# A ConvNeXt block and a 3x3 convolution: transposes back from the convolution layout by pairs of channels, and other PSUM banks in the last stage

**Profile.** One profiled execution on the slowest core, in us unless ns is written; L12 is line 12 of the kernel. 1 busy time (PEld: TensorE's weight loads), 2 busy tenths in 40 slices (PEclk: granted clock), 3 DMA queues, 4 the chain that ended last, 5 costly groups with the idle time before them and its releaser, 6 DMA issues.

```text
span 1029.5 us, 22791 instructions
## 1 busy us (share of the span) xinstructions
PE 966.0 (94%) x6342; PEld 693.0 (67%) x6342; DVE 812.9 (79%) x1477; ACT 764.0 (74%) x1379; POOL 415.1 (40%) x357
## 2 busy tenths in 40 slices
PE   5899999999999378999999999999999985999998
PEld 4688888888888266666666666666666633777775
DVE  5678888888888577888888888888888685777876
ACT  3688888888887366799888888899888832666664
POOL 2567777777777145333323333333323110111110
PEclk9899999999999776999999999999999997999999
DMA  7566666666663392555555555555553244899995
GB/s 188 148 206 204 198 192 194 199 194 199 198 199 124 104 248 70 175 165 170 167 169 173 165 162 160 162 173 170 165 172 109 81 141 147 278 294 293 296 297 177
DMA packets 110260, 188.47 MB, mean 183 GB/s; under 512 B 17357, under 2 KB 104036, under 8 KB 107268
## 3 DMA queue, kind: packets, MB, share of 16 engines
q1 hardware_dynamic: 99988, 173.55, 57.2%
q10 hardware_dynamic: 10240, 14.53, 4.7%
HBM read 129.77 MB, written 58.25 MB: 183 GB/s over the span
## 4 chain that ended last, share of the span: by engine, by line
PE 87%; DMA 4%; DVE 4%; ACT 2%; issue 1%; SPq 1%; POOL 1%; ACTq 0%; DVEq 0%; POOLq 0%
PE psum L664 35%; PE psum L740 23%; PE psum L682 7%; PE psum L730 6%; PE psum L731 6%; PE psum L732 6%; PE psum L636 4%; DMA arena<-lines_a 1%; DMA arena_r<-y_scratch 1%; ACT arena L858 1%; DMA arena_r<-stats_scratch 1%; DMA z_scratch<-arena 1%; DVE arena L1082 0%; POOL arena_r L568 0%; DMA lines_a<-arena 0%
## 5 line engine op out<-in xcount | busy, mean ns | idle before, releaser
L664 PE MATMUL psum<-arena_r 112*128 112x464 f32 x1536 | 382.5, 391 | 10.0 <-DVE arena_r L995 6.0
L664 PEld LDWEIGHTS psum<-arena_r 112*128 112x128 f32 x1536 | 277.6, 191 | 56.6 <-issue 9.5
L740 PE MATMUL psum<-arena,w2s 128*96 128x448 f32 x672 | 268.1, 544 | 2.8 <-DVE w2s L1107 2.8
L891 ACT ACTIVATE arena<-psum,b1g 128x448 f32<-128x448 f32 x336 | 202.1, 630 | 61.0 <-PE psum L732 61.0
L568 POOL TENSOR_TENSOR arena_r<-arena,arena_r 96x448 fp32r<-96x448 f32 x112 | 136.6, 1220 | 266.2 <-DVE arena_r L1068 234.6
L740 PEld LDWEIGHTS psum<-arena,w2s 128*96 128x96 f32 x672 | 110.3, 164 | 120.4 <-issue 113.2
L730 PE MATMUL psum<-arena_r,w1h 96*128 96x448 f32 x336 | 153.5, 457 | 15.6 <-POOL arena_r L568 15.6
L800 ACT ACTIVATE arena<-psum,bias_a 64x112 f32<-64x112 f32 (+1 forms) x288 | 107.6, 407 | 64.0 <-PE psum L664 51.1
L557 POOL TENSOR_TENSOR arena<-arena 128x448 f32<-128x448 f32 x96 | 110.5, 1151 | 98.3 <-DVE arena L1023 98.3
L788 ACT ACTIVATE arena_r<-psum 112x448 fp32r<-112x448 f32 x192 | 93.4, 542 | 65.1 <-PE psum L636 61.6
L858 ACT ACTIVATE arena<-arena 128x1792 bf16<-128x1792 f32 (+1 forms) x91 | 136.8, 1503 | 2.7
(11 more groups left out here) (100 smaller groups left out, 1082.2 us busy)
## 6 DMA issues: line engine op xcount, KB each, us to landing
arena<-in_x_dram SPq DMA_DIRECT2D x95, 224.0 KB, 5.1
arena<-lines_a SPq DMA_DIRECT2D x46, 448.0 KB
arena<-z_scratch SPq DMA_DIRECT2D x87, 224.0 KB, 4.6
y_scratch<-arena SPq DMA_DIRECT2D x96, 196.0 KB, 4.8
arena<-in_x_dram SPq DMA_DIRECT2D x112, 168.0 KB, 2.6
z_scratch<-arena SPq DMA_DIRECT2D x112, 168.0 KB, 2.0
arena_r<-y_scratch SPq DMA_DIRECT2D x98, 168.0 KB, 2.6
arena_r<-stats_scratch SPq DMA_DIRECT2D x98, 168.0 KB, 3.1
```

Of the source, the lines that this page charges most:

```text
L664: mm = nc.tensor.matmul(p_conv[s % 2][:, 0:NCOL], w[:, p, s, TW * k:TW * k + TW], v[:, p, s, slot0 + k:slot0 + k + JP, :].rearrange("p j i ...
L740: mm = nc.tensor.matmul(p_o[k][0:C, 0:CH], w2s[:, p, m, :], hid[p][:, m, CH * t:CH * t + CH], start=(m == 0), stop=(m == MT - 1))
L891: nc.scalar.activation(hid[p][:, m, CH * t:CH * t + CH], p_h[m][:, 0:CH], ACT.Gelu, bias=b1g[:, m:m + 1]).then_inc(gelu_done, 1)
```

**Starting point.**

- median of 3 runs: 1029.27 us (1028.33 to 1031.36)
- the profiled execution's own time: 1031.37 us
- its span in the profile: 1029.5 us
- TensorE matmuls busy: 966.0 us, 94% of the span
- TensorE weight loads busy: 693.0 us, 67%
- VectorE busy: 812.9 us, 79%
- ScalarE busy: 764.0 us, 74%
- GpSimd busy: 415.1 us, 40%
- chain that ended last: PE 87%, DMA 4%, DVE 4%, ACT 2%
- mean granted TensorE clock: 0.965 of full speed

**Computes.**

```python
def _block(x, dw_w, dw_b, ln_w, ln_b, w1, b1, grn_gamma, grn_beta, w2, b2):      # x: (16, 96, 56, 56) f32
    y = conv_general_dilated(x, dw_w, padding 3, 7x7, one filter for each channel) + dw_b
    y = y.transpose(0, 2, 3, 1)
    y = (y - mean(y)) * rsqrt(var(y) + 1e-6) * ln_w + ln_b                        # over the 96 channels
    y = gelu(y @ w1 + b1)                                                         # 96 -> 384
    gx = sqrt(sum(y * y, over the image))
    y = grn_gamma * (y * gx / (mean(gx) + 1e-6)) + grn_beta + y
    return x + (y @ w2 + b2).transpose(0, 3, 1, 2)                                # 384 -> 96

def _L1_conv_ref(x, weight, bias):
    w = sign(weight) * 2 ** round(log2(abs(weight)))                              # after a clamp
    xq = clip(floor(x * 65536) / 65536, -32768, 32767)
    return conv_general_dilated(xq, w, padding 1, 3x3, one filter for each channel) + the bias rounded alike

def reference(x, ...):
    return _L1_conv_ref(_block(x, ...), L1_conv_weight, L1_conv_bias)
```

**Patch.** The transposes back of two channels run together, behind channels 1 and 3 of a batch, into one pair of banks, and one `out_copy` takes both channels. Channels 0 and 1, and 2 and 3, are convolved with no transposes between them. In stage c banks 6 and 7, until now the way back's second pair, become a second pair for the input. The semaphores `back` and `out` count pairs, and SyncE's stores come two steps later.

```diff
--- before.py
+++ after.py
@@ -209,7 +209,7 @@
         psum = ctx.enter_context(nc.psum_tensor("psum", [128, 8, BANK], F32))
         bank = [psum[:, i, :] for i in range(8)]
         p_conv, p_in = bank[2:4], psum[:, 0:2, :]
-        p_back = {"a": [psum[:, 4:6, :]], "c": [psum[:, 4:6, :], psum[:, 6:8, :]]}
+        p_back = {"a": [psum[:, 4:6, :]], "c": [psum[:, 4:6, :]]}
         mean = bank[6][:, 0:NPIX]
         p_stat = psum[:, 0:2, :]
         p_h, p_o = bank[0:3], bank[6:8]
@@ -280,6 +280,8 @@
 
         def in_pair(S, b, u):
 
+            if S is stages["c"]:
+                return psum[:, 6 * u:6 * u + 2, :]
             return psum[:, 4 * u:4 * u + 2, :] if isinstance(b, int) and b == 0 else p_in
 
         def in_bank(S, b, u, half):
@@ -300,13 +302,13 @@
             low, high = slice(0, LSTEP), slice(LSTEP, TW)
             return ((to[:, 1:RP], odd[:, 0:RP - 1], slice(0, TW)), (to[low, 0], even[low, 0], low), (to[high, 0], odd[high, RP - 1], high))
 
-        def two_before(b, s, p):
-
-            return (b, s - 2, p) if s >= 2 else (b - 1, s + 2, 1 - p)
-
-        def rows_group(p, s):
-
-            return ost[:, p, s, :].rearrange("p (n r w) -> p n r w", r=2, w=W)
+        def pair_before(b, s, p):
+
+            return (b, 0, p) if s == CB - 1 else (b - 1, 1, 1 - p)
+
+        def rows_group(p, u):
+
+            return ost[:, p, 2 * u:2 * u + 2, :].rearrange("p k (n r w) -> p (k n) r w", r=2, w=W)
 
         def evicted(eng, S, b, s):
 
@@ -360,7 +362,7 @@
 
         def store_channel(eng, S, dst, b, k, p):
 
-            eng.wait_ge(S["out"], CB * b + k + 1)
+            eng.wait_ge(S["out"], 2 * b + k // 2 + 1)
             eng.dma_start(image_runs(dst, CB * b + k), ost[:, p, k, :]).then_inc(S[f"st{p}"], 16)
 
         def load_runs(eng, src, c, images, p, k, done):
@@ -435,16 +437,14 @@
                                 load_channel(S, src, b + 2, k, p)
                                 if k == 0:
                                     tables(b + 2, p)
-                            if k >= 2 and not (first and p == 0):
-                                store(b - 1, k - 2, 1 - p)
-                            if k < 2 and not first:
-                                store(b - 2, k + 2, p)
+                            if not first:
+                                store(b - 2, k, p)
                 body(0, True, False)
                 with sp.Fori(1, NBODY - 2) as it:
                     body(it, False, False)
                 body(NBODY - 2, False, False)
                 body(NBODY - 1, False, True)
-                for n in range(C - 6, C):
+                for n in range(C - 2 * CB, C):
                     b, k = divmod(n, CB)
                     store(b, k, b % 2)
 
@@ -624,7 +624,7 @@
                     else:
                         last = isinstance(b, int) and b == NBATCH - 1 and u == 1
                         pe.wait_ge(S[f"x{p}{u}"], 16 * (b - p) + (32 if S is stages["a"] else 0) + (16 if last else 0))
-                    need(pe, S["xt"], 4 * b + 2 * u - (2 if isinstance(b, int) and b == 0 else 0))
+                    need(pe, S["xt"], 4 * b + 2 * u - (2 if S is stages["c"] or isinstance(b, int) and b == 0 else 0))
 
                 def tin(b, u, p):
 
@@ -668,19 +668,23 @@
 
                 outs = p_back["a" if S is stages["a"] else "c"]
 
-                def back_waits(b, s, p):
-
-                    evicted(pe, S, b, s)
-                    need(pe, S["out"], CB * b + s + 1 - len(outs))
-
-                def back(b, s, p):
-
-                    for h in range(RP):
-                        for r in range(2):
-                            q = LSTEP * r
-                            row = (h + r) % RP if S is stages["a"] else h + r
-                            mm = nc.tensor.transpose(outs[s % len(outs)][0:NM, r, W * h:W * h + W],
-                                                     yt[q:q + W, p, s, row], ident[q:q + W, q:q + W])
+                def back_waits(b, u, p):
+
+                    if S is stages["c"] and u == 1:
+                        evicted(pe, S, b, 2)
+                    evicted(pe, S, b, 2 * u + 1)
+                    need(pe, S["out"], 2 * b + u + 1 - len(outs))
+
+                def back(b, u, p):
+
+                    for k in range(2):
+                        for h in range(RP):
+                            for r in range(2):
+                                q = LSTEP * r
+                                row = (h + r) % RP if S is stages["a"] else h + r
+                                at = W * (RP * k + h)
+                                mm = nc.tensor.transpose(outs[u % len(outs)][0:NM, r, at:at + W],
+                                                         yt[q:q + W, p, 2 * u + k, row], ident[q:q + W, q:q + W])
                     mm.then_inc(S["back"], 1)
 
                 for u in range(2):
@@ -700,20 +704,19 @@
                             then_turn = [(b + 1, u, 1 - p) for u in turns[s + 1]] if s + 1 < G else [(b + 2, u, p) for u in TURN[0]]
                             if last and (p == 1 or s + 1 == G):
                                 then_turn = []
-                            backs = [] if first and p == 0 and s < 2 else [two_before(b, s, p)]
+                            backs = [] if s % 2 == 0 or first and p == 0 and s == 1 else [pair_before(b, s, p)]
                             convolve(b, s, p, backs, then_turn)
                             for q in backs:
                                 back(*q)
                 bodies(pe, body)
-                for s in (2, 3):
-                    back_waits(NBATCH - 1, s, 1)
-                    back(NBATCH - 1, s, 1)
+                back_waits(NBATCH - 1, 1, 1)
+                back(NBATCH - 1, 1, 1)
 
 
             conv_stage(stages["a"], KA, 0, ((toep_h, xt_h), (toep_h, xt_l), (toep_l, xt_h)), bias_products)
 
 
-            pe.wait_ge(stages["a"]["out"], C)
+            pe.wait_ge(stages["a"]["out"], 2 * NBATCH)
             pe.wait_ge(stat_in, 1)
             for g in range(G):
                 for r in range(2):
@@ -792,7 +795,7 @@
                     act.wait_ge(S["conv"], n + 1)
                     if isinstance(b, int) and b == 0 and s == 0 and rows_too:
                         act.wait_ge(bias_in, 16)
-                    need(act, S["back"], n + 1 - 2 * CB)
+                    need(act, S["back"], 2 * b + s // 2 - 3)
                     if S is stages["a"]:
                         need(act, wel, 3 * (n - 2 * CB) + 1)
 
@@ -800,11 +803,11 @@
                         ins = nc.scalar.activation(to, cols, ACT.Identity, bias=bias[part, bass.ds(n, 1)], scale=scale)
                     ins.then_inc(S["yt"], 1)
 
-                def out_copy(b, s, p):
-                    act.wait_ge(S["back"], G * b + s + 1)
-                    if s == 0:
+                def out_copy(b, u, p):
+                    act.wait_ge(S["back"], 2 * b + u + 1)
+                    if u == 0:
                         need(act, S[f"st{p}"], 32 * (b - p))
-                    nc.scalar.activation(rows_group(p, s), forwards(p_back["a"][0][0:NM], RP), ACT.Identity).then_inc(S["out"], 1)
+                    nc.scalar.activation(rows_group(p, u), forwards(p_back["a"][0][0:NM], 2 * RP), ACT.Identity).then_inc(S["out"], 1)
 
                 def table_high(b, s, p):
                     if isinstance(b, int) and b == 0:
@@ -834,14 +837,13 @@
                                         table_high(b + 1, q, 1 - p)
                             if rows_too or s < CB - 1:
                                 yt_copy(b, s, p)
-                            if rows_too and not (first and p == 0 and s < 2):
-                                out_copy(*two_before(b, s, p))
+                            if rows_too and s % 2 and not (first and p == 0 and s == 1):
+                                out_copy(*pair_before(b, s, p))
                             if not rows_too and s % 2 and not (first and p == 0):
                                 store_channel(act, S, out_v, b - 1, s, 1 - p)
                 bodies(act, body)
                 if rows_too:
-                    for s in (2, 3):
-                        out_copy(NBATCH - 1, s, 1)
+                    out_copy(NBATCH - 1, 1, 1)
                 else:
                     for s in (1, 3):
                         store_channel(act, S, out_v, NBATCH - 1, s, 1)
@@ -1180,17 +1182,17 @@
 
             S = stages["c"]
 
-            def out_copy(b, s, p):
-                dve.wait_ge(S["back"], G * b + s + 1)
-                if s == 0:
+            def out_copy(b, u, p):
+                dve.wait_ge(S["back"], 2 * b + u + 1)
+                if u == 0:
                     need(dve, S[f"st{p}"], 32 * (b - p))
-                dve.tensor_copy(rows_group(p, s), forwards(p_back["c"][s % 2][0:NM], RP)).then_inc(S["out"], 1)
+                dve.tensor_copy(rows_group(p, u), forwards(p_back["c"][0][0:NM], 2 * RP)).then_inc(S["out"], 1)
 
             def yt_copy(b, p):
```

(9 more changed lines are left out.)

**Effect.**

| | before | after |
|---|---|---|
| median | 1030.32 us (4 runs, 1028.33 to 1031.72) | 1005.22 us (4 runs, 1004.76 to 1008.35) |
| profiled execution: time, span | 1031.37 us, 1029.5 us | 1008.35 us, 1006.2 us |
| granted TensorE clock, mean | 0.965 | 0.963 |
| start to first MLP matmul | 365.2 us | 351.5 us |
| from there to the first transpose of stage c | 495.4 us | 494.9 us |

A forecast was written before the change was run, and what follows sets the result against it. TensorE was taken to bound both convolution stages. From 1029.3 us, 14 off for the 7x7 stage, 6 off for the last stage and 1 added for the end gave 1010 us, range 1003 to 1021.

The forecast's parts named there:

- the last stage: Last convolution stage: a batch goes from about 6.65 to 6.35 us, 0.3 us x 22 batches, taken as 6 us less.
- TensorE leaves the convolution half as often: Both convolution stages: two trips into transposes and back per batch instead of four, about 0.325 us each, 0.65 us less.
- The 7x7 stage: First convolution stage: 24 batches x 0.65 = 15.6 us less at most, 14 us kept as ScalarE and VectorE are busy.
- The bank move: Last stage: a second pair of input banks removes the matmuls' wait for VectorE's difference, 3.6 us over 120 us.
- The last stage, TensorE's part: Last stage: TensorE alone, with the bank wait removed too, would bring a batch from about 6.65 to about 5.9 us.
- The last stage, the step that was mis-sized: Last stage: DMA share already 0.93 at 299 GB/s, so a batch cannot go below 6.2 us; 6.35 us taken.
- The way to the other side: Both convolution stages: waits for one bank pair and longer copies, exceeding the saving by 0.15 us in 96 half-batches, give 1044 us.
- The end: End of the kernel: about 1 us longer, since the last two channels are copied and stored together.

**Why the prediction was right.**

The forecast was 1010 us (1003 to 1021); 1005.2 us was measured, against 1030.3 before. What was forecast for TensorE is there; one term, the last stage, was mis-sized, for a reason that does not hold.

**The main cause: TensorE leaves the convolution half as often.** The forecast said that going from the convolution's matmuls into transposes and back costs 0.325 us beside the work itself, read from four distances between weight loads (it says three), and that a batch of four channels has two such detours instead of four. It holds. Of the 23.3 us between the two spans the 7x7 stage gave 13.7, and with the four detours put back and nothing else the MLP began at 364.5 us, against 365.2 in the old kernel and 351.5 in the changed one, so 13.0 us of them are the detours'. In the last stage fewer detours and the bank move told below gave 9.1 us together; there the two were not told apart on the old order. In the 7x7 stage two channels' matmuls and the transposes behind them take 5.27 + 1.03 us, 6.30 together, where the sum from those prices is 6.28. With only the place of the transposes back undone, and the pair copies kept, TensorE did 1108 instructions in 130 us of this stage, against 1107 before and 1153 with the change. With the pair's 16 transposes in one burst, but apart from those of the input, so that there were four detours again, it did 1107. So neither the fewer copies nor long bursts as such pay; the number of detours does.

**The 7x7 stage.** 14 us were forecast (15.6 less a little for busy ScalarE and VectorE) and 13.7 measured. The forecast has the two engines about 85% busy; from 190 to 320 us of the old kernel VectorE was 82% busy and ScalarE 81%.

**The last stage, TensorE's part.** 0.65 us less in a batch were forecast, and the first half-batches (two channels) of the 3x3 stage at full rate went from 3.25 to 2.91 us, 0.68 us a batch.

**The last stage, the step that was mis-sized.** The forecast took the DMA share of 0.93 at 299 GB/s for a nearly full pipe, put a floor of 6.2 us under a batch, expected 6.35 instead of 6.65, and left only 6 us (its own 0.3 us x 22 is 6.6), less 1 for the end. The stage gave 9.1 us, with 6.22 us a batch instead of 6.61 over most of it, and the floor is not there: with all stores issued from ScalarE's queue the same bytes moved at 331 GB/s, TensorE did 1361 instructions in 100 us (5.88 us a batch), and the kernel took 1001.5 us. What does hold the changed kernel at 6.27 us a batch from 880 to 980 us is SyncE: it issues four loads, two table loads and two stores for each batch, 0.32 to 0.64 us each with about 0.2 us between many of them. In the changed kernel it waited for TensorE only 1.2 us in 110, and with its two stores moved to ScalarE's queue 24.4 us. That the batch still came out near the 6.35 us is luck: the limit that was named did not act, and another stood close to it. The Trainium skill, "DMA: Bandwidth & Descriptors", section "Issuing engines are not separate DMA queues", says that issuing from several engines saves only the time the sequencer takes to initiate a transfer, usually small beside the transfer itself. The trace agrees with the mechanism; here that time was 0.63 us for a store of about 4.5 us, and in the last stage it was the limit.

**The bank move.** The change also gave the input of the last stage a second pair of PSUM banks, taken from the way back. The forecast counted this as the removal of 3.6 us of waits in 120 us, for VectorE's difference that frees the input's only pair. It is worth far more, since grouping makes those waits worse: with the transposes grouped and the banks left as they were, the weight loads waited 19.4 us in 100 for that difference, once in every half-batch, the kernel took 1026.0 us, and the last stage took 177.4 us instead of 159.8, longer than the 168.9 of the old kernel.

**The way to the other side.** The forecast named a wait of the transposes for their single pair of banks and its longer copy. With pairs it hardly came about: the copy of 1.08 us has a half-batch of 2.9 us or more, and from 880 to 990 us of the changed kernel the weight loads waited for it twice, 1.3 us in all. It is real one step away: with one pair of banks and pair copies, but transposes back behind every channel, TensorE waited for that copy in every half-batch, and the kernel took 1051.3 us. In the last stage, then, grouping and the bank move pay together: against the old kernel grouping with the old banks lost 8.5 us there, and the new banks and pair copies with TensorE's old order lost 20. The old order and single copies on the new banks were not tried.

**The end.** About 1 us longer was forecast. From the last convolution matmul to the end of the span it was 6.0 us before (from 1023.55 us) and 7.3 after (from 998.9 us).

Why a detour costs what it does is read, not tested: the first transpose's weight load begins 0.22 to 0.32 us after that of the last matmul has ended, at every detour shown, while within the convolution the load of the next matmul's weights goes on under the one before, every 0.211 us. The Trainium skill, "TensorE: Matmul & The Clock Gate", section "The mechanism", says a weight load is pulled ahead of running matmuls where its row group does not conflict or it goes to the background weight buffer. The trace agrees within the convolution, where 24 loads took 4.95 us under 24 matmuls; no run here tells why it does not happen at the switch.

**What to carry to other kernels.**

On an engine that never idles, count the changes of kind in its stream and price one from two bursts of different lengths: slope for the work, intercept for the change; grouping is worth the intercept times the number removed. Before grouping, look at what each buffer's release had as slack, for grouping spends it: here the same grouping won 9.1 us or lost 8.5 in the last stage by where two PSUM banks stood. A high DMA share is no proof of a full pipe: first sum what the issuing queue does for one round of the loop, and try the same bytes from another queue.

**What the runs showed of the hardware that was not expected.**

- A DMA share of 0.93 to 0.95 (293 to 310 GB/s) still had room. The same transfers ran at 331 GB/s and a share of 1.00 when ScalarE's queue issued all the stores and not half of them, and a load then landed in a median of 5.0 us instead of 4.7.
- SyncE, with eight transfers of 112 to 224 KB a batch to issue, was the limit of a stage at 6.1 to 6.3 us a batch while TensorE, VectorE and the DMA engines were all over 0.75 busy (0.97, 0.80 and 0.95).
